# Natural column order of the count matrix, and a fourth layer whose hops read seven buffers and no reordered copy

**Profile.** The page is one execution under the profiler, slowest core; times in us unless marked ns, Lnnn a source line. Parts: engine busy times, 40 slices in busy tenths (PEclk is TensorE's granted clock), DMA queues, the critical chain, the costliest instruction groups (busy, mean ns, idle before and its releaser), DMA issues. The chain is left out here.

```text
span 7569.6 us, 111259 instructions
## 1 busy us (share of the span) xinstructions
PE 5172.3 (68%) x32496; PEld 4086.2 (54%) x32496; DVE 3056.1 (40%) x3604; ACT 1807.5 (24%) x3868; POOL 3939.7 (52%) x3496
## 2 busy tenths in 40 slices
PE   0132888888888888506988958777777777515566
PEld 0031555555555555404655558777777777515565
DVE  2585777777777777533011021111111111131101
ACT  0001454555555555300000002222222222100000
POOL 0273888888888888630000027777777777630000
PEclk9955888888888888757998965555555555558898
DMA  7112555555555555405877937666666666507675
GB/s 293 27 29 75 137 155 148 145 156 145 154 151 149 155 145 147 105 18 173 274 248 230 298 101 204 200 191 208 194 209 192 207 194 202 144 15 233 215 261 183
DMA packets 585295, 1269.32 MB, mean 168 GB/s; under 512 B 188701, under 2 KB 354334, under 8 KB 559464
## 3 DMA queue, kind: packets, MB, share of 16 engines
q1 hardware_dynamic: 306856, 735.61, 30.6%
q10 hardware_dynamic: 166656, 412.78, 16.2%
q0 software_dynamic: 111424, 117.64, 8.7%
HBM read 931.07 MB, written 491.89 MB: 188 GB/s over the span
## 5 line engine op out<-in xcount | busy, mean ns | idle before, releaser
L559 POOL DMA_INDIRECT att_gl<-tab_l,att_ix x1568 | 1947.5, 1242 | 487.4 <-issue 461.8
L1032 POOL DMA_INDIRECT sum_gl<-tab_l,sum_ixs x1568 | 1556.5, 993 | 564.3 <-issue 498.7
L799 ACT ACTIVATE att_acc<-att_pc 128x392 bf16<-128x392 f32 x2352 | 1084.3, 496 | 1393.2 <-PE att_pc L578 1246.8
L575 PE MATMUL att_pc<-att_ohl,att_ohv 128*128 128x392 bf16 x2352 | 853.0, 363 | 272.4 <-DVE att_ohl L674 271.9
L986 PE MATMUL sum_pm<-sum_msg,sum_S 128*128 128x64 f32 x3136 | 679.3, 409 | 452.2 <-ACT sum_msg L1009 452.0
L578 PE MATMUL att_pc<-att_acc,att_ohv 128*128 128x392 bf16 x2352 | 844.4, 359 | 164.7 <-ACT att_acc L799 160.9
L986 PEld LDWEIGHTS sum_pm<-sum_msg,sum_S 128*128 128x128 f32 x3136 | 652.8, 318 | 485.6 <-issue 485.4
L1597 PE MATMUL l_pn<-l_a,l_E 128*128 128x392 bf16 x4704 | 787.2, 331 | 77.9 <-DVE l_E L1510 68.8
L956 DVE TENSOR_TENSOR sum_t<-sum_pb,sum_gl 128x512 f32<-128x512 f32 x196 | 135.5, 691 | 1651.5 <-DMA sum_gl<-tab_l,sum_ixs 1403.7
L968 PE MATMUL sum_pb<-sum_wbs,sum_ea 64*128 64x64 f32 x3136 | 694.7, 419 | 25.3 <-DMA sum_ea<-in_ea64T 25.3
L968 PEld LDWEIGHTS sum_pb<-sum_wbs,sum_ea 64*128 64x128 f32 x3136 | 676.2, 329 | 37.1 <-DMA sum_ea<-in_ea64T 25.5
(11 more groups left out here) (306 smaller groups left out, 5210.9 us busy)
## 6 DMA issues: line engine op xcount, KB each, us to landing
A<-att_acc SPq DMA_DIRECT2D x2352, 98.0 KB
l_a<-A SPq DMA_DIRECT2D x294, 784.0 KB, 4.4
l_at<-AT SPq DMA_DIRECT2D x98, 1568.0 KB
att_dall<-in_dst ACTq DMA_DIRECT2D x224, 448.0 KB
sum_dall<-in_dst SPq DMA_DIRECT2D x196, 512.0 KB, 4.9
sum_a<-A SPq DMA_DIRECT2D x49, 1568.0 KB
AT<-sum_at ACTq DMA_DIRECT2D x49, 1568.0 KB, 7.3
tot<-att_o ACTq DMA_DIRECT2D x56, 1022.0 KB
```

The lines of the kernel that those rows point to most:

```text
L559: nc.gpsimd.indirect_dma_start(out=gl[s][:, c, :], out_offset=None, in_=g.tab_l, in_offset=bass.IndirectOffsetOnAxis(ap=ix[s][:, c:c + 1], ...
L575: nc.tensor.matmul(pc[c][m % 2][:, 0:LO], ohv[c][h][:, m, :, 0], ohl[c][h][:, m // 2, :, m % 2], start=True, stop=False)
L799: nc.scalar.activation(acc[c][m][:, :], pc[c][m % 2][:, 0:LO], ACT.Copy).then_inc(s_acc[c], 1)
L1032: nc.gpsimd.indirect_dma_start(out=gl[s][:, j, :], out_offset=None, in_=g.tab_l, in_offset=bass.IndirectOffsetOnAxis(ap=ixs[s][:, j:j + 1] ...
```

**Old kernel.**

| | us |
|---|---|
| median of 3 runs | 7591.94 |
| lowest and highest | 7583.48 to 7595.69 |
| profiled execution | 7571.41 |
| its span, first to last instruction | 7569.6 |
| edge loop of the first layer | about 2430 |
| second layer, products | about 930 |
| third layer, main loop | about 2010 |
| fourth layer, from its norm to the end of hop 2 | about 735 |

**Computes.**

```python
# second layer, per step (the kernel does three products)
neigh = segment_sum(emb[col], row)
emb = relu(base + neigh @ W2.T)
# fourth layer: K_HOPS = 2, self loops added
norm = deg_inv_sqrt[row] * deg_inv_sqrt[col]
h = x
for _ in range(2):
    h = segment_sum(norm[:, None] * h[row], col)
out = relu(h @ W.T + b)
```

**Patch.** Columns of `A` go into natural order: `hi` is the quotient of `src` by 392, `lo` the remainder, computed in floating point with a rounding constant. The copies to `nb` in the second layer write adjacent elements. In the fourth layer `scr_e3` and `Eq` are gone; there are seven buffers `at` and seven PSUM banks; the first seven loads are issued beside the layer norm; the two hops are one block; each hop has its own `E3`; DVE works in pieces of seven tiles (`piece`, 128 x 448), and PE in its first tile of a hop waits for each piece. The third layer keeps its form.

```diff
-        hi = st.sb("hi", [P, IT, P], I32)
+        hi = st.sb("hi", [P, IT, P])
...
-                step(v.tensor_scalar(hi[:, :, :], sr[:, :, :], HI - 1, None, ALU.bitwise_and))
-                step(v.tensor_scalar(sr[:, :, :], sr[:, :, :], 4, None, ALU.logical_shift_right))
+
                 step(v.tensor_copy(lor[:, :, :], sr[:, :, :]))
+                step(v.tensor_scalar(hi[:, :, :], lor[:, :, :], -(LO - 1) / 2.0, 1.0 / LO, ALU.add, ALU.mult))
+                step(v.tensor_scalar(hi[:, :, :], hi[:, :, :], ROUND, None, ALU.add))
+                step(v.tensor_scalar(hi[:, :, :], hi[:, :, :], -ROUND, None, ALU.add))
+                step(v.scalar_tensor_tensor(out=lor[:, :, :], in0=hi[:, :, :], scalar=-float(LO), in1=lor[:, :, :],
+                                            op0=ALU.mult, op1=ALU.add))
...
-                    pe.wait_ge(s_d, IT + 7 + 6)
+                    pe.wait_ge(s_d, IT + 7 + 8)
...
-                    copy(nb[:, :].rearrange("p (l h) -> p l h", h=HI)[:, :, hi], pn[b][:, 0:LO]).then_inc(sem, 1)
+                    copy(nb[:, hi * LO:(hi + 1) * LO], pn[b][:, 0:LO]).then_inc(sem, 1)
...
+    R, TURNS = PIECE, NT // PIECE
+    HOPS = 2
...
+        at = [st.sb(f"at{s}", [P, NP], BF16) for s in range(R)]
...
+                @block.sync
+                def _(sp):
+                    for s in range(R):
+                        sp.dma_start(at[s][:, :], g.AT[s * P:(s + 1) * P, :]).then_inc(s_in[s], 16)
...
+                    def turn(i):
+                        for s in range(R):
+                            sp.wait_ge(s_mm[s], i + (done + 1))
+                            sp.dma_start(at[s][:, :], g.AT[bass.ds(i * (R * P) + (R + s) * P, P), :])\
+                                .then_inc(s_in[s], 16)
+
+                    repeat(sp, TURNS - 1, turn)
+                    if hop == 0:
+                        for s in range(R):
+                            sp.wait_ge(s_mm[s], TURNS)
+                            sp.dma_start(at[s][:, :], g.AT[s * P:(s + 1) * P, :]).then_inc(s_in[s], 16)
...
+                        wait_reuse(pe, s_y[s], i + done)
+                        pe.wait_ge(s_in[s], (i + done) * 16 + 16)
                         for q in range(NT):
+                            if isinstance(dt, int) and dt == 0 and q % PIECE == 0:
+                                pe.wait_ge(s_d, ready(hop, q // PIECE))
+                            mm = nc.tensor.matmul(pn[s][:, 0:3 * D], at[s][:, q * P:(q + 1) * P], E3[hop][:, q, :],
...
+                for i in range(TURNS):
+                    step(v.tensor_tensor(piece(g.h, i), piece(g.h, i), spread(piece(dis, i), small), ALU.mult))
+                    split_piece(v, step, piece(g.h, i), E3[0], i, r)
...
+                            v.tensor_reduce(yv, pn[s][:, 0:3 * D].rearrange("p (k d) -> p d k", k=3), AX_X, ALU.add)\
+                                .then_inc(s_y[s], 1)
...
+                        step(v.tensor_tensor(piece(y, i), piece(y, i), piece(g.h, i), ALU.add))
+                        step(v.tensor_tensor(piece(y, i), piece(y, i), spread(piece(dis, i), small), ALU.mult))
+                        if hop + 1 < HOPS:
+                            step(v.tensor_tensor(piece(g.h, i), piece(y, i), spread(piece(dis, i), small), ALU.mult))
+                            split_piece(v, step, piece(g.h, i), E3[1], i, r)
```

More of the change, by code:

```diff
@@ L51 @@
 OUTSIDE = 1.0e6
+ROUND = 1.5 * 2.0 ** 23
+PT7 = 7
+PIECE = NT // PT7
 class Names:
@@ L1753, in layer2, with piece, split_piece, hops @@
         add_relu(nc, g, "l2r", Z, g.d["L2_Ub"])
+def piece(t, i):
+    return t[:, bass.ds(i * PIECE, PIECE), :]
+def split_piece(dve, step, x, E3, i, r):
+    split3(dve, step, x, [E3[:, bass.ds(i * PIECE, PIECE), k * D:(k + 1) * D] for k in range(3)], r[:, :, :])
 def layer3(nc, g):
-    R = 2
+    with Stage(nc, "l3y") as outer:
+        y = outer.sb("y", [P, NT, D])
+        hops(nc, g, y)
+        node_product(nc, g, "l3w", [y], g.d["L3_WT"], g.h)
+        add_relu(nc, g, "l3r", g.h, g.d["L3_b"])
+def hops(nc, g, y):
+    R, TURNS = PIECE, NT // PIECE
+    HOPS = 2
     with Stage(nc, "l3") as st:
+        dis = st.sb("dis", [P, NT, 1])
+        at = [st.sb(f"at{s}", [P, NP], BF16) for s in range(R)]
+        s_in, s_mm = ([st.sem(f"{k}{s}") for s in range(R)] for k in ("in", "mm"))
         with Stage(nc, "l3n") as sn:
@@ L1763, in layer3, with ready, tiles @@
                 layernorm_relu(nc, g, sn, block, s_ln, s_act, s_h)
-        dis = st.sb("dis", [P, NT])
-        y = st.sb("y", [P, NT, D])
-        r = st.sb("r", [P, NT, D])
-        E3 = st.sb("E3", [P, NT, 3 * D], BF16)
-        Eq = st.sb("Eq", [P, NT, 3 * D], BF16)
-        at = [st.sb(f"at{s}", [P, NP], BF16) for s in range(R)]
-        pn = [st.ps(f"pn{s}", [P, 512]) for s in range(R)]
-        s_d, s_a, s_w, s_go = (st.sem(k) for k in ("d", "a", "w", "go"))
-        s_q, s_rd = st.sem("q"), st.sem("rd")
-        s_in, s_used, s_mm, s_y = ([st.sem(f"{k}{s}") for s in range(R)] for k in ("in", "used", "mm", "y"))
-        full = [P, NT, D]
-        parts = [E3[:, :, k * D:(k + 1) * D] for k in range(3)]
-        with st.block() as block:
-            @block.vector
-            def _(dve):
-                step = InOrder(dve, s_d)
-                step(nc.vector.tensor_scalar(dis[:, :], g.deg_dst[:, :], 1.0, None, ALU.add))
-                dve.wait_ge(s_a, 1)
-                step(nc.vector.reciprocal(dis[:, :], dis[:, :]))
+                @block.sync
+                def _(sp):
+                    for s in range(R):
+                        sp.dma_start(at[s][:, :], g.AT[s * P:(s + 1) * P, :]).then_inc(s_in[s], 16)
+        E3 = [st.sb(f"E3{k}", [P, NT, 3 * D], BF16) for k in range(HOPS)]
+        r = st.sb("r", [P, PIECE, D])
+        pn = [st.ps(f"pn{s}", [P, 512]) for s in range(R)]
+        s_d, s_a, s_go = (st.sem(k) for k in ("d", "a", "go"))
+        s_y = [st.sem(f"y{s}") for s in range(R)]
+        small = [P, PIECE, D]
+        FIRST, STEP = 2, 6
+        NEXT = FIRST + STEP * TURNS
+        per = (STEP + 2, 2)
+        def ready(hop, c):
+            return FIRST + STEP * (c + 1) if hop == 0 else NEXT + per[0] * (c + 1)
+        def tiles(eng, body):
+            def turn(i):
+                for s in range(R):
+                    body(i, s, i * R + s)
+            repeat(eng, TURNS, turn)
+        with st.block() as block:
             @block.scalar
@@ new lines, in _, with turn @@
+                nc.scalar.activation(dis[:, :, :], dis[:, :, :], ACT.Sqrt).then_inc(s_a, 1)
+            @block.sync
+            def _(sp):
+                for hop in range(HOPS):
+                    done = hop * TURNS
+                    def turn(i):
+                        for s in range(R):
[4 more added lines that the diff above has]
+                    if hop == 0:
+                        for s in range(R):
+                            sp.wait_ge(s_mm[s], TURNS)
+                            sp.dma_start(at[s][:, :], g.AT[s * P:(s + 1) * P, :]).then_inc(s_in[s], 16)
@@ L1838, in body, with _ @@
+            @block.tensor
+            def _(pe):
+                for hop in range(HOPS):
+                    done = hop * TURNS
+                    def body(i, s, dt):
+                        wait_reuse(pe, s_y[s], i + done)
+                        pe.wait_ge(s_in[s], (i + done) * 16 + 16)
                         for q in range(NT):
-                            mm = nc.tensor.matmul(pn[s][:, 0:3 * D], at[s][:, q * P:(q + 1) * P], Eq[:, q, :],
+                            if isinstance(dt, int) and dt == 0 and q % PIECE == 0:
+                                pe.wait_ge(s_d, ready(hop, q // PIECE))
+                            mm = nc.tensor.matmul(pn[s][:, 0:3 * D], at[s][:, q * P:(q + 1) * P], E3[hop][:, q, :],
@@ L1842, in _ @@
                     tiles(pe, body)
-                @block.vector
-                def _(dve):
-                    def body(i, s, dt):
-                        dve.wait_ge(s_mm[s], i + b[s] + 1)
-                        dve.sem_inc(s_go, 1)
-                        yv = y[:, :, :].rearrange("p t d -> p (t d)")[:, bass.ds(dt * D, D)]
-                        nc.vector.tensor_reduce(yv, pn[s][:, 0:3 * D].rearrange("p (k d) -> p d k", k=3), AX_X,
-                                                ALU.add).then_inc(s_y[s], 1)
-                    tiles(dve, body)
@@ L1874, in scratch @@
     g.AT = dram("AT", [NP, NP], BF16)
-    g.scr_win, g.scr_e3 = dram("scr_win", [IT * P + 2]), dram("scr_e3", [NP, 3 * D], BF16)
+    g.scr_win = dram("scr_win", [IT * P + 2])
 def layer0(nc, g):
```

65 lines of the change are left out of this document (17 added, 48 removed).

**Outcome.** The kernel now needs 4.0% less time.

| | before | after |
|---|---|---|
| median | 7591.17 us (8 runs, 7579.65 to 7611.25) | 7292.45 us (8 runs, 7260.05 to 7316.88) |
| ratio of the medians, 95% interval | | 0.960, 0.958 to 0.963 |
| profiled execution | 7571.41 | 7271.71 |

The forecast was 7307.9 in a range of 7288 to 7350. Between the two profiled executions lie 299.7 us.

The account below looks back on a forecast made before the run. Stages follow one another, no one engine sets the end; the fourth layer's PE waits for `AT` loads. Fourth layer -280.0, item columns +0.6, copies -4.6 sum to -284.0 us: 7591.9 becomes 7307.9, range 7288 to 7350.

Parts of the forecast that it names:

- Step 1 and 2: Fourth layer's start: `dis` ready as before, a 0.52 us barrier goes; DVE's seven pieces take 27.5 us, cutting costs 6.8.
- Step 3 and 4: Hop 1's first tile: 1.0 us of matmuls behind the last piece, loads hidden; the clock's rise costs 2 us.
- Step 5: Hop 1: 48 tiles at 4.10 us each, 196.8 us, with loads 25 us ahead.
- Step 6 and 7: Boundary between hops 6.4 us, 2.3 beyond a tile; then hop 2's 49 tiles 200.9 us and an end of 1.8.
- Item columns: Changed DVE operations computing the columns: 4.2 us more work, +0.6 us after the wait for `near` covers the rest.
- Copies of the second layer: Adjacent instead of strided copies to `nb`: 0.8 us per half matrix, times six, -4.6 us; bounds 0 and -5.3.
- Edge loop and third layer: Stages with the same instructions: 0 us change; a move of more than 10 us would prove the forecast wrong.
- A: Rival: DMA sets the hops' pace at about 4.5 us a tile: 7319 us, up to 7350; chance 0.12.
- B: Rival: seven buffers are no faster than streams now seen, 302 or 288 GB/s: 7397 or 7420 us; chance 0.09.
- C: Rival: PE stays at 1.2 GHz in the hops, 6.53 us a tile: 7544 us; chance 0.03.
- D: Rival: code fetches at PE's 12 loop jumps cost 4 us each, 48 us: 7356 us; chance 0.03.
- E: Rival: the edge loop's clock falls from 0.87 to 0.77, slower than before: 7626 us; chance 0.02.

Follow-up runs that it names:

- late-loads run: Changed kernel with the first seven loads issued at the head of the hops' block instead of beside the layer norm: 7269.92 us.
- half-products run: Changed kernel with only 25 of the 49 matmuls of each hop tile, all loads kept: 7229.22 us.
- seven buffers alone: Kernel before with only seven buffers and seven PSUM banks in the fourth layer's hops: 7419.54 us, ratio 0.977 to the kernel before.
- strided copies: Changed kernel with the second layer's copies to `nb` written with the stride of 16 elements again: 7286.60 us.
- extra copies: Changed kernel with two more adjacent copies per engine into unread tiles ahead of each half pass of the second layer: 7322.07 us.
- changed kernel's second profile: Changed kernel again, unchanged, five rounds: median 7282.25 us; its profiled execution was its slowest, 7296.82.
- two loads ahead: Changed kernel, all seven buffers kept, but SP's loads run no more than two tiles ahead of PE: 7473.86 us.
- three loads ahead: Changed kernel, all seven buffers kept, but SP's loads run no more than three tiles ahead of PE: 7319.69 us.
- whole split: Changed kernel with hop 1's values scaled and split in one go over all 49 tiles, not in seven pieces: 7274.04 us.

**Why the prediction came out as it did.**

- **What bounds the kernel:** as read. The hops' wait for `AT` was the stall, and PE sets the pace once it is gone. One sign was off: I wrote that the hops' idle time of 311.7 would fall to about 30, and it is 58.1, because the page counts the time beside the layer norm too. From `dis` on it is 22.9, where my cross-check had 27.
- **Step 1 and 2, pieces:** 27.5 us expected, 27.6 measured (6786.80 to 6814.38), the 6.8 of cutting bought nothing in hop 1.
- **Step 3 and 4, first tile and rise:** sum expected 28.5 after `dis`, started at 29.1; rise 2, measured 1.84. The loads were hidden, and the late-loads run shows that they would be without being early.
- **Step 5, tiles:** 4.10 expected, 4.04 to 4.05 measured (in hop 1 as a mean, since DVE's pieces hold up some sums). I had added the loop's register work; none shows. 196.0 from first to last sum of hop 1 against 198.8.
- **Step 6 and 7, boundary and hop 2:** boundary 6.4 expected, 7.70 measured, plus 0.73 in the tile behind it, for the pause of 3.02 us brought the clock down for a moment (4.77, then 4.04). The faster tiles pay it back: 202.6 against 203.2 for both steps. End: 1.91 against 1.8.
- **Fourth layer in all:** -280.0 expected, -282.8 measured.
- **Item columns:** +0.6 expected, +0.8 measured; DVE no longer waits for `near`.
- **Copies of the second layer, the term that was mis-sized:** -4.6 expected, -34.3 measured in that stage. (0.8 times six is 4.8; 4.6 goes with the 2.0 for four copies that stands among the signs.) The copies were right: four take 1.98 on DVE and 1.67 on ACT where it was 2.77, and the six pauses fell from 18.2 to 13.2 us together, -5.0. But I priced a shorter pause at its own length. Behind it stood 3 x 98 products at 1.2 GHz, and with 2.17 us of pause in place of 3.06 they ran at 2.4 GHz in this execution: 60.9 to 33.5, -27.4. (The passes' other 1.8 is the rest.) I had looked at the clock in the windows of the hops and of the edge loop and never at these products; the rise of the stage's clock would have had to be a rival with a price of 27 us.
- **Edge loop and third layer:** 0 expected, +7.6 and +10.6. I said that over 10 would prove me wrong there, and by that letter the third layer does. But executions spread as widely. The second layer began at 3479 to 3498 us in the twelve profiled executions with the natural order and at 3480 and 3491 in the two with the old one; from its last product to `dis` it was 2384 to 2414 us in the twelve and 2395 and 2398 in the two. So I take it as the spread between executions; an effect of a few us is not excluded.
- **Total:** of the 15.5 us between forecast and median, the fourth layer gives 2.8 and the copies' own part 0.4. The rest can be the products' clock, which is worth up to 27.4 in one execution and little in another; how often it holds in runs without a profile stays open. That the total came out so close is in part luck: between the profiled executions the second layer brought 29.7 us more than forecast, and more than half of it, 16.6, went in stages that the change leaves alone.
- **Rivals:** A and B fell with the half-products run, C with the clock of 1.00 in the hops, D with 47 tiles in a row at 4.03 to 4.13 in hop 2, across every jump back, E with the edge loop's 0.87.

**What to carry to other kernels.**

Loads that take turns in two buffers are limited by how many are in flight long before the transfers reach their rate (267 GB/s here against 425): count what is queued, and test three and four before you pay for seven. Price a pause of PE by what runs behind it: read the granted clock of the next group, and if that is 0.50, keeping PE busy can give back more than the pause itself. Here filling the pause with unused matmuls kept the clock in 9 groups of 9, and shortening it to 2.17 us in 13 of 21. And where a hop or pass begins with an operation over everything, cutting it into pieces pays only if PE can start behind the first piece with more work than DVE still has: it cost 2.9 us in hop 1 here and gave 54 in the second layer.

**What the runs showed of the hardware that I had not expected.**

- PE's clock in the products behind a pause, over the 3 groups of each profiled kernel. Paused 3.06 to 3.11 us: it fell in 12 of 12 (the kernel before, seven buffers alone, strided copies, extra copies). Paused 2.17: it fell in 8 of 21 (all 3 of the changed kernel's second profile and of two loads ahead, 2 of three loads ahead; none in the changed kernel's first profile and in half products, late loads and whole split). Under 1.1 us at a time, with ten matmuls between: 0 of 9. The groups of one execution tend to go together (slow in at least one group in 4 of 4 executions, in 3 of 7 and in 0 of 3), so the counts say less than they seem to. When it falls differs: in the group shown above 2.8 us and some 30 products in, in the kernel before 1.4 us in, and with extra copies the clock is at 0.50 from the first us of the group.
- Once down, it stayed down to the end of the group with PE busy all the time; behind the same kind of pause ahead of 784 bf16 matmuls (128 x 392) it was back within 5 us.
- One such group of 98 products costs 11.15 us at 2.4 GHz and 21.17 at 1.2.
- Loads of 1568 KB, seven in flight, hold 425 GB/s over 144 us. Three in flight gave 371 at a share of 0.96, and two 267 at 0.74, with tiles 4.04 to 9.25 us apart.
